# Projections as products of two scaled 16-bit parts, and score blocks of the second attention issued two pairs in a row

## The chip, the cores and the metric

The kernel runs on one core of a Trainium2 chip. The metric is the device time of one execution in microseconds (us), as the median of several executions. Engines are named as in the profile: PE (matrix products and transposes), DVE (vector), ACT (scalar, activation functions), POOL (GpSimd) and SP (issues DMAs). Each works through its own program in order and waits on semaphores where it needs another's result.

## The reference: what is computed

16 sequences of 512 tokens, model width 256, 16 heads of 16. Embedding and positions, then two attention layers with residuals. The first layer has a plain layer norm and four projections (q and v low-rank corrected and rescaled); its attention runs over the 16 sequences, for each of the 512 positions by itself. The second has per-sequence weights: a gate takes the two best of eight low-rank experts, and each of q, k, v, o uses main weight plus gated experts. Cut to what matters:

```python
h = take(emb, tokens) + pe
h = h + attn(layernorm(h))         # q, k, v, o projections of 256 x 256, softmax, heads of 16
x = layernorm(h); pooled = x.mean(axis=1)
gates, idx = softmax/top2 of relu(pooled @ gw1.T + gb1) @ gw2.T + gb2
# for each of q, k, v, o:  x @ Wm.T + sum_k gate_k * (x @ Vg.T * Sg) @ Ug.T + b
h = h + o(softmax(q k^T / sqrt(16)) v)
```

## The kernel before

The work is cut in 16 items of 512 tokens (in the first attention 32 positions of all sequences, whose scores are 128x128 blocks on a diagonal; in the second attention one sequence) and goes through setup(), attention(False), gating(), attention(True). Each attention is a software pipeline: while item n has its scores and softmax done, items n+1 to n+3 are prepared and item n-1 is projected out and stored. An item has 4 groups of 4 heads; a group has 4 blocks in the first attention and 16 in the second. A block is a score product (L513, or L515 in four pieces) and a max product (L523, L525) of another group, in the two halves of PE's rows, so that a pair runs at the same time. Scores go to one of two banks and are exponentiated by ACT (L684, "prob"); max products go to one of two banks and are reduced by DVE (L743, L745, "mf"). The reduced maxima are split in two f16 parts (L753, L754, "mh"), turned by PE (token m, L590), copied by DVE (L762, "mrow") and written by a DMA into the next score operands.

Around the blocks the steps are tokens in lists: `Phase.first_work` and `Phase.second_work` give the steps that belong to a group, and `Phase.tokens` deals them out between the blocks. Every engine goes through the same list and takes the tokens that it has a handler for, so the list is each engine's order. The tokens, with their engines:

- s and Ms, a block; pv (PE, L578 or L581), probabilities times values; x (PE L597, DVE L768 and L772): the context is turned into bank T, divided by its sum, and written into ctxn.
- ct0, ct1 (PE L606, ACT L713): ctxn turned into a bank and copied to ctxT. t0, t1 (PE L619, ACT L713): the same for the normalised rows xn, to hnT.
- q0, q1, k0, k1 (PE L630, ACT L699, DVE L779) and v0, v1, o0, o1 (PE L645, DVE L788, L799): projections with f32 weights W. All f32 products take two instructions. Each token of these is dealt out in two pieces.
- wq, wk, wv, wo (POOL L876 and L878, PE L656, DVE L808): the weight of an item. POOL scales the expert factors ("coef", then "uc"), PE multiplies, DVE adds the main weight and writes W.
- vc (POOL L862), value copies; rb (POOL L868), bias on the residual; pg (POOL L887), gather of embeddings by four indirect DMAs; pa (POOL L903), positions; pns, lns (DVE), statistics; nm (POOL L896, L898), inverse root; pna, lna (DVE L838), normalised rows xn and hnew; pl (PE L665, DVE L845), the mean for the gate.

Banks A and B hold all of the ct, t, q, k, v, o, w and pl results, bank T holds m and x: `bank_of` says which. A product into a bank waits until the last one in it has been read out.

## Time and profile before

| | us |
|---|---|
| median of 3 runs (lowest to highest) | 1954.32 (1951.69 to 1956.36) |
| profiled execution, own time | 1949.93 |
| its span | 1948.0 |
| PE busy | 1684.4 (86%) |
| DVE busy | 1344.8 (69%) |
| ACT busy | 1050.3 (54%) |
| POOL busy | 380.4 (20%) |

The first attention runs from about 104 to 728 us, gating and the second attention's start to 835, the second attention to 1935. Shares over the whole span mix these; a stage is read from a stretch of its own. The granted clock of PE is 0.943 of full in the mean.

### The profile page before, as it was taken

What the parts mean: (1) busy time and instruction counts of PE and PEld (TensorE: products, weight loads), DVE (VectorE), ACT (ScalarE), POOL (GpSimd) and SP (SyncE); (2) the same over time, 40 slices, a digit from 0 to 9 for tenths busy, and PEclk for the clock granted to TensorE, in tenths of its full rate; (3) what the DMA queues carried; (4) which work ended last, traced back from release to release, by engine and by line L of the source; (5) the groups of instructions that cost most, each with busy time, mean ns of one, the idle gap of its engine ahead of it and who ended that gap; (6) DMA issues with size and microseconds to landing.
All of it is one profiled execution on the core that took longest, in us unless ns stands there. A gap on an engine that the chain in (4) does not pass through costs nothing.

```text
span 1948.0 us, 38480 instructions
## 1 busy us (share of the span) xinstructions
PE 1684.4 (86%) x11671; PEld 761.4 (39%) x11671; DVE 1344.8 (69%) x2737; ACT 1050.3 (54%) x1692; POOL 380.4 (20%) x796
## 2 busy tenths in 40 slices
PE   1478888888888873689999999999999999999997
PEld 0245555555555542223333333333333333333332
DVE  3277776777766753577777777777777777777782
ACT  0144444444444441056666766667666666666675
POOL 3243233323333121101111101101111111110110
PEclk9779899898998996789999999999999999999999
DMA  4344545545554421212222222122112221222111
GB/s 116 103 154 150 168 148 158 157 143 162 158 150 151 131 93 41 86 44 64 65 70 68 73 71 66 58 79 73 60 62 73 68 70 58 67 73 78 54 45 33
DMA packets 173743, 182.27 MB, mean 94 GB/s; under 512 B 21184, under 2 KB 165480, under 8 KB 173680
## 3 DMA queue, kind: packets, MB, share of 16 engines
q1 hardware_dynamic: 169072, 172.02, 28.4%
q0 software_dynamic: 3072, 8.39, 1.6%
q10 hardware_dynamic: 1536, 1.05, 0.2%
q8 instruction: 36, 0.59, 0.1%
q14 instruction: 27, 0.22, 0.0%
HBM read 96.20 MB, written 83.89 MB: 92 GB/s over the span
## 4 chain that ended last, share of the span: by engine, by line
PE 42%; DVE 9%; issue 4%; ACT 3%; DMA 0%; DVEq 0%; SPq 0%; ACTq 0%
PE ctxp L578 10%; PE sc L513 9%; DVE mf L743 7%; PE bankB L630 3%; PE bankA L630 3%; PE mx L523 3%; PE bankB L645 3%; PE bankA L645 3%; ACT prob L684 2%; PE bankT L597 1%; PE bankB L656 1%; PE bankA L656 1%; ACT part_k L699 1%; DVE mrow L762 1%; PE bankA L619 1%
## 5 line engine op out<-in xcount | busy, mean ns | idle before, releaser
L684 ACT ACTIVATE prob<-sc,expscale_f 128x512 f32<-128x512 f32 x1024 | 669.5, 688 | 362.4 <-PE sc L513 337.6
L743 DVE TENSOR_REDUCE mf<-mx 128x1 f32<-128x512 f32 x1024 | 663.4, 681 | 113.4 <-PE mx L523 111.6
L523 PE MATMUL mx<-kstack,qstack 56*128 56x512 f16 x1024 | 378.0, 394 | 19.3 <-DVE mf L743 12.1
L513 PE MATMUL sc<-qstack,kstack 58*128 58x512 f16 x1024 | 367.3, 387 | 24.4 <-ACT prob L684 18.3
L684 ACT ACTIVATE prob<-sc,expscale_a 128x512 f32<-128x512 f32 x256 | 171.1, 687 | 231.3 <-PE sc L515 196.3
L578 PE MATMUL ctxp<-prob,vp 128*32 128x512 f32 x2048 | 276.1, 611 | 0.8 <-ACT prob L684 0.8
L513 PEld LDWEIGHTS sc<-qstack,kstack 58*128 58x128 f16 x1024 | 86.3, 93 | 350.4 <-ACT prob L684 211.1
L745 DVE TENSOR_REDUCE mf<-mx 128x4 f32<-128x512 f32 x256 | 170.4, 676 | 18.8 <-PE mx L525 18.2
L862 POOL COPY vp<-vs 128x64 f32<-128x64 f32 x512 | 93.1, 234 | 435.0 <-DVE vs L788 340.9
L868 POOL TENSOR_TENSOR res<-res,bias_fo 128x1024 f32<-128x1024 f32 x16 | 37.7, 2355 | 584.5 <-DMA res<-h_rows 584.5
L630 PE MATMUL bankA<-hnT,w_q 128*128 128x512 f32 x256 | 141.5, 648 | 2.5 <-ACT hnT L713 1.8
L630 PE MATMUL bankB<-hnT,w_k 128*128 128x512 f32 x256 | 132.2, 620 | 0.0
L597 PE MATMUL bankT<-ident,ctxS 128*128 128x128 f32 x512 | 86.7, 294 | 52.1 <-DVE mrow L762 38.8
L523 PEld LDWEIGHTS mx<-kstack,qstack 56*128 56x128 f16 x1024 | 86.7, 93 | 107.7 <-DVE mf L743 105.4
L515 PE MATMUL sc<-qstack,kstack 58*128 58x128 f16 x1024 | 105.5, 228 | 17.9 <-DVE mf L745 8.9
L525 PE MATMUL mx<-kstack,qstack 56*128 56x128 f16 x1024 | 106.3, 228 | 3.2 <-DVE mf L745 3.1
L515 PEld LDWEIGHTS sc<-qstack,kstack 58*128 58x128 f16 x1024 | 59.9, 98 | 95.8 <-issue 70.4
L597 PEld LDWEIGHTS bankT<-ident,ctxS 128*128 128x128 f32 x512 | 57.8, 147 | 97.7 <-DVE mrow L762 48.0
L692 ACT COPY ctxS<-ctxp 128x512 f32<-128x512 f32 x128 | 75.1, 587 | 30.4 <-PE ctxp L581 27.6
L645 PE MATMUL bankB<-w_o,ctxT 128*128 128x256 f32 x256 | 83.2, 468 | 6.4 <-ACT ctxT L713 5.7
L619 PE MATMUL bankA<-ident,xn 128*128 128x128 f32 x128 | 25.7, 336 | 64.4 <-DVE xn L838 48.6
L887 POOL DMA_INDIRECT emb_t<-in_emb,idx_t x64 | 63.6, 994 | 84.7 <-DMA idx_t<-in_tokens 46.4
(206 smaller groups left out, 2056.2 us busy)
## 6 DMA issues: line engine op xcount, KB each, us to landing
kstack<-k_stack SPq DMA_DIRECT2D x256, 96.0 KB, 2.3
qstack<-q_stack SPq DMA_DIRECT2D x256, 96.0 KB, 2.3
q_stack<-part_q SPq DMA_DIRECT2D x64, 256.0 KB, 2.2
k_stack<-part_k SPq DMA_DIRECT2D x64, 256.0 KB, 2.4
res<-h_rows SPq DMA_DIRECT2D x32, 512.0 KB, 3.8
pe_t<-in_c_pe SPq DMA_DIRECT2D x16, 512.0 KB, 4.2
h_rows<-emb_t SPq DMA_DIRECT2D x16, 512.0 KB, 2.7
q_stack<-part_q SPq DMA_DIRECT2D x64, 128.0 KB, 2.1
```

What stands on the lines that cost most here:

```text
L513: return mm(to[:], kstack[rows, g, jj, t * P:(t + 1) * P], qstack[rows, g, jj, :], start=True, stop=True)
L515: return mm(to[:, cols], kstack[rows, g, jj, cols], qstack[rows, g, jj, cols], start=True, stop=True)
L523: return mm(to[:], qstack[rows, g, jj, t * P:(t + 1) * P], kstack[rows, g, jj, :], start=True, stop=True)
L525: return mm(to[:, cols], qstack[rows, g, jj, cols], kstack[rows, g, jj, cols], start=True, stop=True)
L578: last = mm(ctxp[32 * j:32 * j + 32, :], vp[:, step, h, :], prob[:, at + j, :], start=(step == 0), stop=(step == ph.steps - 1))
L597: last = nc.tensor.transpose(bank["T"][:, i * P:(i + 1) * P], ctxS[:, i * P:(i + 1) * P], ident[:])
L630: last = mm(bank[ph.bank_of[kind]][:], W[a][:, kc, c * P:(c + 1) * P], hnT[:, kc, :], start=(kc == 0), stop=(kc == KC - 1))
L645: last = mm(bank[ph.bank_of[kind]][:, piece * D:(piece + 1) * D], src[:, kc, i * P:(i + 1) * P], W[a][:, kc, :], start=(kc == 0), stop=(kc ...
L684: nc.scalar.activation(prob[:, at, :], sc[k % 2][:], ACT.Exp, scale=expscale[fam][:, 0:1]).then_inc(s["exp_done"], 1)
L743: ins = nc.vector.tensor_reduce(mf[:, t, j:j + 1], mx[k % 2][:], AX.X, ALU.max, negate=True)
L745: ins = nc.vector.tensor_reduce(mf[:, :, j], mx[k % 2][:].rearrange("p (i q) -> p i q", i=NT), AX.X, ALU.max, negate=True)
L862: ins = nc.gpsimd.tensor_copy(vp[:, i, g * GH:(g + 1) * GH, 0:HD], vs[:, i, g * 64:(g + 1) * 64].rearrange("p (j e) -> p j e", j=GH))
```

## The change

Each projection's f32 product becomes three f16 products: weight and operand are each split in a high f16 part and a low f16 part (what is left), and high x high, high x low, low x high are accumulated. The weights are scaled by a power of two (`fit`) so that the parts fit f16, and the scaling is undone in the exponential's scale and in the residual add (`unfit`).

The parts are made by new steps. In the first attention, xs and hs: ACT copies the high half of xn or hnew, POOL subtracts the low half (128x1024), and ct, t and pl use these. cs: POOL casts and subtracts a group's part of ctxn (128x256). In the second attention, wsq, wsk, wsv, wso: POOL casts and subtracts an item's weight (128x512). The bank transposes take eight f16 instructions in place of four f32, and ACT's copies of them are 128x1024 f16. The normalised rows go to DRAM already split. Gating and setup bound and scale four weights instead of two. Several steps are dealt out elsewhere, and in the second attention other steps come only after every second block (`run_of_blocks`), so that two score/max pairs stand in a row.

```diff
+PRODUCTS = ((0, 0), (0, 1), (1, 0))
+        self.run_of_blocks = 2 if second else 1
...
-            items.append(("wo", n, 0))
+            items += [("wo", n, 0), ("wso", n, 0)]
             if have(n + 1) and n >= 0:
-                items.append(("wv", n + 1, 0))
+                items += [("wv", n + 1, 0), ("wsv", n + 1, 0)]
...
         if g == 3:
+            if have(n + 2):
+                items += [("wq", n + 2, 0), ("wk", n + 2, 0)]
             items.append(("ct0", n, 0))
+            if have(n + 2):
+                items += [("wsq", n + 2, 0), ("wsk", n + 2, 0)]
...
-            turned = [("x", *before)] if have(before[0]) else []
+            turned = [("x", *before), ("cs", *before)] if have(before[0]) else []
...
-                if k >= 1:
+                if k % self.run_of_blocks == self.run_of_blocks - 1:
...
-                        last = mm(bank[ph.bank_of[kind]][:], W[a][:, kc, c * P:(c + 1) * P], hnT[:, kc, :], start=(kc == 0), stop=(kc == KC - 1))
+                        for i, (of_w, of_x) in enumerate(PRODUCTS):
+                            last = mm(bank[ph.bank_of[kind]][:], Wh[a][:, kc, of_w, c * P:(c + 1) * P], hnT[:, kc, of_x, :],
+                                      start=(kc == 0 and i == 0), stop=(kc == KC - 1 and i == 2))
...
+                def split_context(m, value, g):
+                    cols = slice(g * 64, g * 64 + 64)
+                    low = slice(D + g * 64, D + g * 64 + 64)
+                    hold(pool, free["T"], value(use("x", g)))
+                    if not isinstance(m, int) or m > 0:
+                        hold(pool, ready[ph.bank_of[f"ct{g // 2}"]], value(lambda m: ph.use[f"ct{g // 2}", m - 1, 0]))
+                    nc.gpsimd.tensor_copy(ctxh[:, :, cols], ctxn[:, :, cols]).then_inc(s["ctx_high"], 1)
+                    hold(pool, s["ctx_high"], value(lambda m: slot(m, g) + 1))
+                    nc.gpsimd.tensor_tensor(ctxh[:, :, low], ctxn[:, :, cols], ctxh[:, :, cols], ALU.subtract).then_inc(s["ctx_split"], 1)
...
+                def split_weights(a):
+                    def f(m, value, _):
+                        hold(pool, free[ph.bank_of["w" + a]], value(use("w" + a)))
+                        nc.gpsimd.tensor_copy(Wh[a][:, :, 0, :], W[a][:]).then_inc(s["w_high"], 1)
+                        hold(pool, s["w_high"], value(lambda m: split_count(m, a)))
+                        nc.gpsimd.tensor_tensor(Wh[a][:, :, 1, :], W[a][:], Wh[a][:, :, 0, :], ALU.subtract).then_inc(s["w_split"], 1)
...
-                for i, a in enumerate("qk"):
+                for i, a in enumerate("qkvo"):
```

POOL in the loop of the second attention, before: a row of scalings, then the residual, then two more scalings. In brackets is what an instruction waits for; "bankB_ready" is PE's product into bank B, "bankB_free" its read-out.

```order
L876 COPY coef_o<-coef 128x1 [waits f_bankB_ready]
L878 TENSOR_SCALAR uc_o<-uall_o,coef_o 128x256 [waits f_coef_ready]
L876 COPY coef_v<-coef 128x1 [waits f_bankA_ready]
L878 TENSOR_SCALAR uc_v<-uall_v,coef_v 128x256 [waits f_coef_ready]
L868 TENSOR_TENSOR res<-res,bias_fo 128x1024 [waits f_d_res]
L876 COPY coef_q<-coef 128x1 [waits f_bankA_ready]
L878 TENSOR_SCALAR uc_q<-uall_q,coef_q 128x256 [waits f_coef_ready]
L876 COPY coef_k<-coef 128x1 [waits f_bankB_ready]
L878 TENSOR_SCALAR uc_k<-uall_k,coef_k 128x256 [waits f_coef_ready]
```

No instruction here waits for DVE.

The same place on POOL after.

```order
L919 COPY coef_o<-coef 128x1 [waits f_bankB_ready]
L921 TENSOR_SCALAR uc_o<-uall_o,coef_o 128x256 [waits f_coef_ready]
L946 CAST wh_o<-w_o 128x2x256 [waits f_bankB_free]
L948 TENSOR_TENSOR wh_o<-w_o,wh_o 128x2x256 [waits f_w_high]
L919 COPY coef_v<-coef 128x1 [waits f_bankA_ready]
L921 TENSOR_SCALAR uc_v<-uall_v,coef_v 128x256 [waits f_coef_ready]
...
L919 COPY coef_q<-coef 128x1 [waits f_bankA_ready]
L921 TENSOR_SCALAR uc_q<-uall_q,coef_q 128x256 [waits f_coef_ready]
L939 CAST ctxh<-ctxn 128x4x64 [waits f_bankA_ready,f_bankT_free]
L941 TENSOR_TENSOR ctxh<-ctxn,ctxh 128x4x64 [waits f_ctx_high]
L919 COPY coef_k<-coef 128x1 [waits f_bankB_ready]
L921 TENSOR_SCALAR uc_k<-uall_k,coef_k 128x256 [waits f_coef_ready]
```

Splits have come between uc_o and uc_v, and between uc_q and uc_k; uc_v and uc_k moved behind them.

PE in the second attention after, group 1, from the product with uc_o to the one with uc_v.

```order
L683 MATMUL bankB<-uc_o,vall_o 128x256 [waits f_uc_ready,f_bankB_free]
L683 MATMUL bankB<-uc_o,vall_o 128x256
L531 MATMUL sc<-qstack,kstack 128x512 [waits f_exp_done]
L541 MATMUL mx<-kstack,qstack 128x512 [waits f_max_done]
L531 MATMUL sc<-qstack,kstack 128x512 [waits f_exp_done]
L541 MATMUL mx<-kstack,qstack 128x512 [waits f_max_done]
L596 MATMUL ctxp<-prob,vp 32x512 [waits f_exp_done]
L596 MATMUL ctxp<-prob,vp 32x512 x3
L683 MATMUL bankA<-uc_v,vall_v 128x256 [waits f_uc_ready,f_bankA_free]
```

Two score/max pairs and one pv stand between the two products, and both pieces of uc_o's now stand in a row.

POOL in the loop of the first attention, before: the root, the residual, the gathers, positions, values.

```order
L896 TENSOR_SCALAR padded<-aggr 128x8 [waits a_chain]
L898 TENSOR_TENSOR root<-padded,minus_half 128x8 [waits a_var_ready]
L868 TENSOR_TENSOR res<-res,bias_ao 128x1024 [waits a_d_res]
L887 DMA emb_t<-in_emb,idx_t 128x256 [waits a_d_h0,a_xn_ready,a_d_idx]
L887 DMA emb_t<-in_emb,idx_t 128x256 x3
L903 TENSOR_TENSOR emb_t<-emb_t,pe_t 128x1024 [waits a_d_pe,a_d_x]
L862 COPY vp<-vs 128x4x16 [waits a_pv_done,a_bankB_free]
```

Only the residual stands between the root and the gathers.

The same place on POOL after.

```order
L965 TENSOR_TENSOR root<-padded,minus_half 128x8 [waits a_var_ready]
L939 CAST ctxh<-ctxn 128x4x64 [waits a_bankB_ready,a_bankT_free]
L941 TENSOR_TENSOR ctxh<-ctxn,ctxh 128x4x64 [waits a_ctx_high]
L954 TENSOR_TENSOR xh<-xn,xh 128x4x256 [waits a_xn_high]
...
L911 TENSOR_TENSOR res<-res,bias_ao 128x1024 [waits a_d_res]
L939 CAST ctxh<-ctxn 128x4x64 [waits a_bankA_ready,a_bankT_free]
L941 TENSOR_TENSOR ctxh<-ctxn,ctxh 128x4x64 [waits a_ctx_high]
L954 TENSOR_TENSOR hnewh<-hnew,hnewh 128x4x256 [waits a_hnew_high]
L930 DMA emb_t<-in_emb,idx_t 128x256 [waits a_d_h0,a_xn_ready,a_d_idx]
```

Five splits (one of the context is left out) have come between the root and the gathers, each with a wait of its own for DVE or ACT.

## Rows read from the trace of the kernel before

**Rows 1.** Busy time by engine in a stretch of each attention; times from the start.

```profile
core 0: us, PE busy (x) PEld busy (x) DVE busy (x) ACT busy (x) POOL busy (x), PEclk, DMA share, GB/s
500.00:550.00 50.00, 43.76 (x436) 26.91 (x435) 32.70 (x77) 20.87 (x33) 19.13 (x42) 0.90 0.51 153
1300.00:1350.00 50.00, 48.95 (x267) 18.46 (x266) 37.40 (x68) 33.47 (x55) 4.97 (x20) 1.00 0.21 66
```

**Rows 2.** Line L868, once per item: durations, first and last start.

```profile
L868 POOL TENSOR_TENSOR res<-res,bias_ao x16: 2357/2378/2539, 126.9 to 718.9; 128x1024 f32<-128x1024 f32 x16
L868 POOL TENSOR_TENSOR res<-res,bias_fo x16: 2347/2354/2365, 872.0 to 1912.8; 128x1024 f32<-128x1024 f32 x16
```

**Rows 3.** Timeline of PE, second attention: start, us, engine, line, operation.

```profile
1050.61 0.39 PE L513 MATMUL sc<-qstack,kstack 58*128 58x512 f16 x1
...
1050.93 1.12 PE L630 MATMUL bankA<-hnT,w_q 128*128 128x512 f32 x2
...
1051.99 0.39 PE L513 MATMUL sc<-qstack,kstack 58*128 58x512 f16 x1
...
1052.53 1.12 PE L630 MATMUL bankA<-hnT,w_q 128*128 128x512 f32 x2
...
1064.75 1.13 PE L645 MATMUL bankB<-w_o,ctxT 128*128 128x256 f32 x4
...
1065.81 0.39 PE L513 MATMUL sc<-qstack,kstack 58*128 58x512 f16 x1
```

**Rows 4.** Timeline of PE, first attention, projections.

```profile
488.48 1.99 PE L645 MATMUL bankB<-w_v,hnT 128*128 128x256 f32 x8
...
501.13 1.98 PE L630 MATMUL bankA<-hnT,w_q 128*128 128x512 f32 x4
...
510.67 3.44 PE L645 MATMUL bankB<-w_o,ctxT 128*128 128x256 f32 x8 [0.34 <-ACT ctxT L713]
```

**Rows 5.** Timeline of POOL, second attention, group 1.

```profile
1044.61 0.19 POOL L876 COPY coef_o<-coef 128x1 f32 x1
...
1044.99 0.92 POOL L878 TENSOR_SCALAR uc_o<-uall_o,coef_o 128x256 f32<-128x256 f32 x1 [0.20 <-POOL coef_o L876]
...
1045.86 0.19 POOL L876 COPY coef_v<-coef 128x1 f32 x1
...
1046.25 0.92 POOL L878 TENSOR_SCALAR uc_v<-uall_v,coef_v 128x256 f32<-128x256 f32 x1 [0.20 <-POOL coef_v L876]
```

**Rows 6.** Timeline of PE and DVE: a weight's add, and a turn with its normalisation.

```profile
1039.83 0.38 PE L656 MATMUL bankA<-uc_q,vall_q 128*128 128x256 f32 x1
...
1040.25 0.69 DVE L808 TENSOR_TENSOR w_q<-bankA,main_q 128x512 f32<-128x512 f32 x1 [0.90 <-PE bankA L656]
...
1048.01 0.65 PE L597 MATMUL bankT<-ident,ctxS 128*128 128x128 f32 x4
...
1049.53 0.42 DVE L772 TENSOR_TENSOR ctxn<-bankT,rden 128x256 f32<-128x256 f32 x1 [0.15 <-DVE rden L768]
```

**Rows 7.** Timeline of POOL, first attention, over one item.

```profile
491.33 2.40 POOL L868 TENSOR_TENSOR res<-res,bias_ao 128x1024 f32<-128x1024 f32 x1 [9.06 <-DMA res<-h_rows]
...
520.82 1.68 POOL L898 TENSOR_TENSOR root<-padded,minus_half 128x8 f32<-128x8 f32 x1 [0.18 <-POOL padded L896]
531.55 2.43 POOL L868 TENSOR_TENSOR res<-res,bias_ao 128x1024 f32<-128x1024 f32 x1 [9.05 <-DMA res<-h_rows]
535.75 1.11 POOL L887 DMA_INDIRECT emb_t<-in_emb,idx_t  x1 [1.77 <-DVE xn L838]
...
544.39 2.34 POOL L903 TENSOR_TENSOR emb_t<-emb_t,pe_t 128x1024 f32<-128x1024 f32 x1 [3.79 <-DMA emb_t<-in_emb,idx_t]
546.68 2.17 POOL L862 COPY vp<-vs 128x64 f32<-128x64 f32 x12
```

**Rows 8.** Timeline of DVE, first attention: normalised rows, residual add, statistics.

```profile
491.12 3.42 DVE L838 TENSOR_SCALAR xn<-emb_t,aggr,root 128x256 f32<-128x256 f32 x4
...
516.11 0.69 DVE L799 TENSOR_TENSOR hout<-bankA,res 128x512 f32<-128x512 f32 x1 [1.19 <-PE bankA L645]
...
519.78 0.41 DVE L824 BATCH_NORM_AGGREGATE aggr<-stats_ln 128x2 f32<-128x6 f32 x4 [0.15 <-DVE stats_ln L821]
...
538.33 1.46 DVE L838 TENSOR_SCALAR hnew<-hout,aggr,root 128x256 f32<-128x256 f32 x4
```

**Rows 9.** Timeline of ACT in gating: a square, a weight's scaling.

```profile
752.33 0.63 ACT L1100 ACTIVATE spare<-main_q 128x512 f32<-128x512 f32 x1
...
764.90 0.72 ACT L1103 ACTIVATE main_q<-main_q,fit_f 128x512 f32<-128x512 f32 x1 [9.36 <-DVE sall L1046]
```

**Rows 10.** Stretches around two falls of the granted clock, columns as in rows 1.

```profile
507.70:511.10 3.40, 2.04 (x18) 1.43 (x19) 3.01 (x13) 1.76 (x3) 2.36 (x14) 0.99 0.98 347
511.10:514.50 3.40, 3.40 (x10) 2.65 (x9) 1.21 (x5) 0.10 (x1) 0.00 (x0) 0.51 0.05 20
...
1412.20:1415.60 3.40, 3.40 (x16) 0.85 (x8) 1.12 (x3) 1.13 (x3) 0.00 (x0) 0.50 0.33 102
```

More of the change, by code:

```diff
@@ L127, in first_work @@
                 late.append(("s2", n - 1, 0))
-            if have(n + 2):
-                items += [(x, n + 2, 0) for x in ("q0", "k0")]
             if have(n + 1):
@@ L162, in second_work @@
             if have(n + 2):
-                items += [(x, n + 2, 0) for x in ("t0", "t1", "wq", "wk")]
+                items += [("t0", n + 2, 0), ("t1", n + 2, 0)]
         return items, late
@@ L478, in attention @@
         uc_count = lambda m, a: uc_order.index((a, m)) + 1
+        split_order = [(kind[2], m) for n in range(-1, ITEMS + 1) for kind, m, _ in ph.tokens(n) if kind in ("wsq", "wsk", "wsv", "wso")]
+        split_count = lambda m, a: split_order.index((a, m)) + 1
         def hold(eng, semaphore, count):
@@ L638, in f @@
                             before_use(pe, value, kind)
-                            if kind == "v0" and second:
-                                read_out(value, kind, "wv")
+                            if half == 0 and second:
+                                pe.wait_ge(s["w_split"], value(lambda m: split_count(m, a)))
                             if kind == "o0":
-                                read_out(value, kind, "ct0", "ct1", *(["wo"] if second else []))
+                                read_out(value, kind, "ct0", "ct1")
                         i = 2 * half + piece
                         for kc in range(KC):
-                            last = mm(bank[ph.bank_of[kind]][:, piece * D:(piece + 1) * D], src[:, kc, i * P:(i + 1) * P], W[a][:, kc, :],
-                                      start=(kc == 0), stop=(kc == KC - 1))
+                            for no, (of_w, of_x) in enumerate(PRODUCTS):
+                                last = mm(bank[ph.bank_of[kind]][:, piece * D:(piece + 1) * D], src[:, kc, of_x, i * P:(i + 1) * P],
+                                          Wh[a][:, kc, of_w, :], start=(kc == 0 and no == 0), stop=(kc == KC - 1 and no == 2))
                         if piece:
@@ L662, in pool_tokens @@
                     before_use(pe, value, "pl")
-                    pe.wait_ge(s["hnew_ready"], value(lambda m: m + 1))
+                    pe.wait_ge(s["hnew_split"], value(lambda m: m + 1))
                     for i in range(NT):
-                        last = mm(bank[ph.bank_of["pl"]][0:BATCH, 0:D], mean_sel[:], hnew[:, i, :], start=(i == 0), stop=(i == NT - 1))
+                        for part_no in range(2):
+                            last = mm(bank[ph.bank_of["pl"]][0:BATCH, 0:D], mean_h[:], hnewh[:, i, part_no * D:(part_no + 1) * D],
+                                      start=(i == 0 and part_no == 0), stop=(i == NT - 1 and part_no == 1))
                     last.then_inc(ready[ph.bank_of["pl"]], 1)
@@ L712, in f, with high_rows @@
                             act.wait_ge(ready[ph.bank_of["o1"]], value(lambda m: ph.use["o1", m - 1, 0]))
-                        nc.scalar.copy(to, bank[ph.bank_of[kind]][:]).then_inc(free[ph.bank_of[kind]], 1)
+                        nc.scalar.copy(to.rearrange("p a t -> p (a t)"), bank[ph.bank_of[kind]][:].bitcast(F16)).then_inc(free[ph.bank_of[kind]], 1)
                     return f
-                ph.run(act, dict(s=exponent, md=max_rows, pv=copy_context, q0=high_part("q", 0), k0=high_part("k", 0), q1=high_part("q", 1),
-                                 k1=high_part("k", 1), t0=copy_bank("t0", hnT[:, 0, :]), t1=copy_bank("t1", hnT[:, 1, :]),
-                                 ct0=copy_bank("ct0", ctxT[:, 0, :]), ct1=copy_bank("ct1", ctxT[:, 1, :])))
+                def high_rows(src, dst, made, done, freed):
+                    def f(m, value, _):
+                        act.wait_ge(s[made], value(lambda m: m + 1))
+                        if not isinstance(m, int) or m > 0:
+                            for semaphore, count in freed:
+                                act.wait_ge(semaphore, value(lambda m: count(m - 1)))
+                        nc.scalar.copy(dst[:, :, 0:D], src[:]).then_inc(s[done], 1)
+                    return f
+                more = {} if second else dict(
+                    xs=high_rows(xn, xh, "xn_ready", "xn_high", [(ready[ph.bank_of["t1"]], lambda m: ph.use["t1", m, 0])]),
+                    hs=high_rows(hnew, hnewh, "hnew_ready", "hnew_high", [(ready[ph.bank_of["pl"]], lambda m: ph.use["pl", m, 0]),
+                                                                         (d_out2, lambda m: 16 * (m + 1))]))
+                ph.run(act, more | dict(s=exponent, md=max_rows, pv=copy_context, q0=high_part("q", 0), k0=high_part("k", 0), q1=high_part("q", 1),
+                                 k1=high_part("k", 1), t0=copy_bank("t0", hnT[:, 0]), t1=copy_bank("t1", hnT[:, 1]),
+                                 ct0=copy_bank("ct0", ctxT[:, 0]), ct1=copy_bank("ct1", ctxT[:, 1])))
             piece = {"q0": 1, "k0": 2, "q1": 3, "k1": 4}
@@ L1074, in _ @@
                 pe.wait_ge(s_f, 1)
[L1075 removed]
+                nc.tensor.matmul(sc[1][:, 0:8], ones[:], bound[:].rearrange("p s a -> p (s a)"), start=True, stop=True).then_inc(s_e, 1)
                 for c in range(KC):
```

190 lines of the change are left out of this document (111 added, 79 removed).

## Prediction

> **What bounds the kernel now.** I first read the busy shares in stretches of time [rows 1]. In the first attention PE is busy 43.76 of 50 us, in the second 48.95 of 50, and no other engine comes near that (DVE 32.70 and 37.40, ACT 20.87 and 33.47, POOL 19.13 and 4.97). So a microsecond off PE's own program is worth most of a microsecond in the second attention; in the first, PE already waits for others for 6 us in 50. The residual add on POOL marks the items [rows 2]: 592.0 us for 15 intervals in the first attention (39.5 per item), 1040.8 for 15 in the second (69.4).
>
> **What the change takes off PE.** I read what an instruction occupies from start to start, since PE's ends are modelled. In [rows 3] a single score/max pair takes 1050.61 to 1050.93, 0.32 us; two pairs in a row 1051.99 to 1052.53, 0.54. So 512 columns of f16 cost 0.22, and each new run of pairs 0.10 on top. A f32 piece of a q or k projection (two instructions) takes 1050.93 to 1051.99, 1.06; one of o (four instructions) 1064.75 to 1065.81, also 1.06. Three f16 products in its place: 3 x 0.22 and 0.10 to 0.14 for the first weight load, 0.78. With 8 pieces of q and k and 8 of v and o per item this is 16 x 0.28 = 4.5 us. Two pairs in a row make 30 runs of pairs where 42 were: 12 x 0.10 = 1.2. The bank transposes become 8 f16 ones instead of 4 f32, which I count at nothing: PE runs through them either way, and what they cost without that cover is their wait for the bank, below. Together about 5.8 us per item of the second attention, and 4.2 in the first, by the same count on [rows 4] (q 1.98 for four instructions, o 1.99 for eight, at full clock).
>
> **What it adds on POOL.** Casts and subtractions of 256 to 1024 columns. The trace has no POOL cast. Its nearest rows are a copy of 64 columns (2.17 for twelve, 0.18 each) and a scaling of 256 columns (0.92) [rows 5, 7]; for the subtraction the two-input add of 1024 columns, 2.40 [rows 7], so 2.3 ns per column. I take 0.4 for a cast of 256 columns, 0.6 for 512, and 0.65 and 1.25 for the subtractions: split_context ("cs") 1.25 with its handshake, split_weights ("ws") 2.1. Bounds of a cast are 0.18 and 0.92 (256), 0.18 and 1.84 (512).
>
> **Second attention, group 1.** Before, POOL computes coef_o, uc_o, coef_v, uc_v in a row [rows 5]. Now the split of w_o stands between uc_o and coef_v, and it waits for DVE's add of w_o, which waits for PE's product with uc_o. PE comes to uc_v after two pairs and one pv, 0.54 + 1.0 = 1.54 us. The other way round it takes 0.2 + 0.69 for the add (start 1040.25 behind a product that ends at 1040.21, [rows 6]), 2.1 for the split and 0.2 + 0.2 + 0.92 for uc_v [rows 5]: 4.3. PE stands still for 4.3 - 1.54, 2.8 to 2.9 us. Queued behind its wait are all score and max products of the group, so ACT and DVE run dry too.
>
> **Second attention, group 3.** POOL now has uc_q, the split of the context, uc_k. The split waits for DVE's ctxn, which follows PE's turn of the context: 1048.01 to 1049.95 is 1.94 [rows 6]. Then 1.25 for the split and 1.3 for uc_k, 4.5. PE reaches uc_k after the turn (0.62) and two pairs (0.54): a stall of 3.3.
>
> **Second attention, the rest.** ct0 now stands right behind the product with uc_k in the same bank and waits for DVE's add, 0.9; the copies of t0, t1, ct0, ct1 on ACT double (128x1024 f16 for 128x512 f32), of which I put 0.7 on the path. Costs 2.9 + 3.3 + 1.6 = 7.8, savings 5.8: **+2.0 per item, +32 for 16**.
>
> **First attention.** Here the wait is a loop through POOL, which works in order. I follow one item from the end of its value copies (time 0), with [rows 4, 7, 8]: context split 1.25, turn 0.6, a copy of twice the width 1.0, o0 and o1 in f16 2.6, residual add 0.69, handshakes 1.0: 7.2. From the add (ends 516.80) the statistics end at 520.19, so 10.6 here; the root (to 522.50) is at 12.9. DVE then has the context's normalisation, reductions of six blocks and the rest of k1 ahead of xn, 5.1: xn starts at 15.7. xn 1.4, ACT's high half 1.2, POOL's low half 2.4, context split 1.25, residual add 2.4: 24.4. The next context split waits for DVE, which by the same count has its ctxn ready at 26.5 (2.0 of it because xn, 1.46 for hnew's like shape alone, took 3.42 beside POOL's add). Split and low half of hnew: 30.4. Four gathers 4.9 (535.75 to 540.6), their landing 3.8 to 4.4, positions 2.35, value copies 2.17: **43.9**, where this item took 40.2 (the add at 491.33 to that at 531.55). PE's saving doesn't shorten the loop except in o0 and o1, counted. +3.7 x 15 = **+55**.
>
> On that contention, the Trainium skill ("SBUF — State Buffer", section "Who interferes with whom") says that VectorE with two SBUF inputs or in a two-port mode and GpSimd lock each other out for the whole instruction. The row of 3.42 beside 2.40 agrees in kind; biting at one more place per item of the first attention it would put 2.0 x 15 = 30 us on the sum, as an estimate.
>
> **Once.** Gating squares and scales four weights instead of two: seven more squares at 0.53 to 0.75 and two more scalings at 0.8, in a row on ACT [rows 9], about 6. The prologue of the second attention has five weights through product, add, 2.1 of split and the next uc in turn, about 8; setup and the first prologue 6. **+20**.
>
> **How the numbers follow.** 55 + 32 + 20 = 107 on the profiled execution's 1949.9, so 2057; the median of the runs lies 4.4 above it, so **2061 us**. Casts at their dear end add 0.5 per context and 1.2 per weight split on the path, 1.7 x 16 + 1.5 x 15 = 50 more; at the cheap end some 19 less. This main case, 2000 to 2110, has 0.45.
>
> *Covered waits (faster).* If the splits take less than PE's way to the next product (below 1.54 in group 1, 1.16 in group 3) or PE has queued work that I overlooked, the savings show: 69.4 - 4.6, and in the first attention 39.5 - 2.0 (its PE is not the whole bound). 1949.9 - 73 - 30 + 20 + 4.4 = 1871. For it speaks that PE is 98% busy in the second attention; against it that both waits close a ring through PE itself, so nothing earlier can be done ahead. 0.17.
>
> *One of the two.* Only the first attention's loop binds (1949.9 + 55 - 73 + 20 + 4.4 = 1956), or only the second's stalls (1949.9 - 30 + 32 + 20 + 4.4 = 1976). 0.18, split over faster 0.05, same 0.03, slower 0.10.
>
> *Half clock behind the new stalls (slower still).* After a stretch with PE busy 2.04 of 3.40 us, the granted clock fell to 0.51 for the next 3.4, and once in the second attention to 0.50 [rows 10]; that is 1.2 instead of 2.4 GHz. o0 then took 3.44 against 1.99 [rows 4], 1.45 more. If each of two new stalls per second item brings that, 1.45 x 32 = 46: 2107. It decides where a stall of 3 us comes on top of PE's usual short waits. 0.15. The Trainium skill ("TensorE: Matmul & The Clock Gate", section "HAM oscillation — how this bites in real kernels") describes this as a loop that stalls between bursts of matmuls and begins each burst throttled; by that rule, 2107 is the time.
>
> *The products aren't cheaper.* 256-column products of v and o might not hide their weight loads (0.10 each): 12 x 0.2 = 2.4 for 1.99. With q and k as above the saving in the second attention falls from 5.8 to 3, and o0, o1 lengthen the loop by 2: 2061 + 45 + 30, near 2135. 0.05.
>
> Chances: faster by over 0.2% (about what a measurement of this kernel can tell from no change) 0.17 + 0.05 = 0.22; within 0.03; slower 0.10 + 0.45 + 0.15 + 0.05 = 0.75. Where the time is slower, the range of that case is 1960 to 2140; the faster case holds 1850 to 1945 and is cut at 1900, which leaves out some 0.12 there and 0.06 above 2140.
>
> **What the profile after would show.** Right: PE idle for about 3 us ahead of the first product with uc_v and the second weight's uc_k, released by POOL's uc, once per item; items of some 71 us in the second and 43 in the first attention; PE busy under 90% of a second-attention stretch; f16 pieces at 0.78. Wrong: uc_v ready before PE asks (PE idle under 0.5 there), a POOL cast of 512 columns under 0.2, or items under 66 and 39 us; then the ring isn't closed and the faster case stands.

## The result, and the profile after

The changed kernel takes 2107.48 us (median of 4 runs, 2104.38 to 2115.64); the kernel before, in runs beside it, 1953.01. The ratio is 1.0805 (95% interval 1.0764 to 1.0846): slower by 154 us, where 107 were forecast.

Where the time went is read from the first and last exponential of each attention (ACT's line 713 after, 684 before). The rows are those lines' entries in the view of one source line; the first pair is before, the second after.

```profile
L684 ACT ACTIVATE prob<-sc,expscale_f x1024: 677/687/718, 835.3 to 1934.7; 128x512 f32<-128x512 f32 x171
L684 ACT ACTIVATE prob<-sc,expscale_a x256: 678/687/707, 104.4 to 727.3; 128x512 f32<-128x512 f32 x128
```

```profile
L713 ACT ACTIVATE prob<-sc,unfit_f x1024: 678/688/723, 913.6 to 2091.1; 128x512 f32<-128x512 f32 x171
L713 ACT ACTIVATE prob<-sc,unfit_a x256: 678/687/721, 111.6 to 774.1; 128x512 f32<-128x512 f32 x128
```

| stage (us) | before | after | more | forecast |
|---|---|---|---|---|
| to the first exponential | 104.4 | 111.6 | 7.2 | 6 |
| first attention | 622.9 | 662.5 | 39.6 | 55 |
| between the two | 108.0 | 139.5 | 31.5 | 14 |
| second attention | 1099.4 | 1177.5 | 78.1 | 32 |
| behind the last exponential | 13.3 | 16.4 | 3.1 | 0 |

The table is of the two profiled executions, which differ by 159.5 us. The same table for each experiment is what the sections below use. Kernels whose first attention is the same program (after, e1, e2, e6) lie between 657 and 663 there, so differences up to 6 us in that stage tell nothing; the second attention of e1, e4, e7, e10, e11 and e12, also one program, lies between 1074 and 1078. Busy time in the two stretches of [rows 1], after:

```profile
500.00:550.00 50.00, 35.66 (x486) 22.59 (x482) 34.98 (x86) 25.14 (x36) 23.03 (x36) 0.93 0.48 146
1300.00:1350.00 50.00, 43.15 (x254) 15.24 (x252) 35.80 (x66) 31.17 (x50) 14.66 (x21) 0.95 0.24 77
```

PE went from 43.76 to 35.66 and from 48.95 to 43.15 of 50 us, and the items still became longer: the time that PE was relieved of is idle now. What PE waits for in the second attention (view of waits, 1028 to 1933 us, 12 items: us in total, times, longest):

```profile
PE bankB L683 <- POOL uc_k L921: 40.3, 12, 3.4
PE bankA L683 <- POOL uc_v L921: 30.8, 12, 2.6
PE sc L531 <- ACT prob L713: 14.5, 28, 0.7
PE bankB L640 <- DVE vs L830: 13.5, 12, 1.1
PE bankB L625 <- DVE w_k L852: 9.4, 12, 0.8
```

The first two are the two stalls of the prediction, once per item each, 3.36 and 2.57 us in the mean (3.3 and 2.8 to 2.9 forecast). One of them on the timeline, with POOL's side:

```profile
1117.77 0.38 PE L531 MATMUL sc<-qstack,kstack 58*128 58x512 f16 x1
1121.55 0.70 PE L683 MATMUL bankB<-uc_k,vall_k 128*128 128x256 f32 x2 [3.40 <-POOL uc_k L921]
...
1124.37 1.22 PE L683 MATMUL bankB<-uc_k,vall_k 128*128 128x256 f32 x2
1126.38 1.04 PE L625 MATMUL bankB<-identh,ctxh 128*128 128x128 f16 x8 [0.78 <-DVE w_k L852]
```

```profile
1118.98 0.40 POOL L939 CAST ctxh<-ctxn 128x256 f16<-128x256 f32 x1 [10.14 <-DVE ctxn L814]
1119.57 0.67 POOL L941 TENSOR_TENSOR ctxh<-ctxn,ctxh 128x256 f16<-128x256 f32 x1 [0.18 <-POOL ctxh L939]
1120.18 0.19 POOL L919 COPY coef_k<-coef 128x1 f32 x1
1120.57 0.92 POOL L921 TENSOR_SCALAR uc_k<-uall_k,coef_k 128x256 f32<-128x256 f32 x1 [0.21 <-POOL coef_k L919]
```

POOL had been idle for 10.14 us before the split, waiting for DVE's ctxn; uc_k, which waits for nothing new, stood behind it. The same product takes 0.70 us at 1121.55 and 1.22 at 1124.37: behind the stall the clock falls. In stretches, columns as in rows 1:

```profile
1109.50:1118.00 8.50, 8.50 (x49) 2.80 (x46) 7.43 (x15) 5.74 (x11) 0.00 (x0) 1.00 0.32 105
1118.00:1123.10 5.10, 1.70 (x12) 0.57 (x14) 2.14 (x5) 1.65 (x3) 3.54 (x6) 0.99 0.20 58
1123.10:1129.90 6.80, 6.02 (x30) 2.34 (x24) 2.81 (x5) 3.03 (x5) 2.06 (x3) 0.51 0.00 0
```

Granted is 1.00, then 0.99 while PE stands still, then 0.51 (1.2 of 2.4 GHz) for 6.8 us. In other items there are two shorter stretches at 0.50, one behind each stall, as here behind the product with uc_v that starts at 1243.96:

```profile
1239.00:1245.90 6.90, 4.29 (x24) 1.38 (x22) 3.58 (x7) 2.72 (x5) 2.81 (x4) 1.00 0.22 76
1245.90:1249.30 3.40, 3.40 (x18) 0.97 (x20) 2.61 (x6) 1.87 (x4) 1.43 (x2) 0.50 0.55 153
```

In the loop (13 items) the clock falls behind every stall at uc_k and behind 8 of the 13 at uc_v, for 109 us in all. Before, it fell three times in this attention, at 855.8, 1412.2 and 1657.9, for 3.4 us each; the row at 1412.20 is one of them [rows 10].

### The profile page after: what moved, and what is told of

It reads as the page before. It is cut to its first block, busy times and chain, and to the rows that moved or that the text cites. A ratio compares the mean times of both kernels' runs of the same rounds, so it can differ in the third digit from the quotient of the medians.

```text
span 2107.5 us, 42299 instructions
## 1 busy us (share of the span) xinstructions
PE 1592.8 (76%) x12951; PEld 718.5 (34%) x12951; DVE 1347.1 (64%) x2744; ACT 1129.5 (54%) x1745; POOL 692.5 (33%) x1212
## 4 chain that ended last, share of the span: by engine, by line
PE 40%; DVE 6%; issue 5%; ACT 5%; POOL 3%; DMA 1%; ACTq 0%; SPq 0%; POOLq 0%; DVEq 0%
PE ctxp L596 11%; PE sc L531 9%; PE mx L541 6%; ACT prob L713 4%; DVE mf L785 3%; PE bankA L655 2%; PE bankA L672 2%; PE bankA L683 2%; PE bankB L655 2%; PE bankB L672 2%; PE bankB L683 2%; POOL uc_k L921 1%; POOL uc_v L921 1%; PE bankB L625 1%; PE bankT L615 1%
## 5 line engine op out<-in xcount | busy, mean ns | idle before, releaser
L713 ACT ACTIVATE prob<-sc,unfit_f 128x512 f32<-128x512 f32 x1024 | 646.0, 687 | 327.7 <-PE sc L531 322.4
L785 DVE TENSOR_REDUCE mf<-mx 128x1 f32<-128x512 f32 x1024 | 650.7, 681 | 190.7 <-PE mx L541 187.8
L713 ACT ACTIVATE prob<-sc,unfit_a 128x512 f32<-128x512 f32 x256 | 172.4, 688 | 224.4 <-PE sc L533 201.2
L596 PE MATMUL ctxp<-prob,vp 128*32 128x512 f32 x2048 | 291.3, 643 | 1.2 <-ACT prob L713 1.2
L939 POOL CAST ctxh<-ctxn 128x256 f16<-128x256 f32 x128 | 50.9, 397 | 642.0 <-DVE ctxn L814 642.0
L531 PEld LDWEIGHTS sc<-qstack,kstack 58*128 58x128 f16 x1024 | 78.6, 94 | 260.2 <-ACT prob L713 174.3
L655 PE MATMUL bankA<-hnT,wh_q 128*128 128x512 f16 x384 | 115.3, 431 | 15.9 <-ACT hnT L742 14.9
L541 PEld LDWEIGHTS mx<-kstack,qstack 56*128 56x128 f16 x1024 | 82.5, 94 | 101.5 <-DVE mf L785 95.3
L655 PE MATMUL bankB<-hnT,wh_k 128*128 128x512 f16 x384 | 103.5, 410 | 0.0
L941 POOL TENSOR_TENSOR ctxh<-ctxn,ctxh 128x256 f16<-128x256 f32 x128 | 85.7, 670 | 19.2 <-POOL ctxh L939 16.0
L533 PEld LDWEIGHTS sc<-qstack,kstack 58*128 58x128 f16 x1024 | 58.8, 96 | 79.2 <-issue 48.3
L640 PE MATMUL bankA<-identh,xh 128*128 128x128 f16 x256 | 21.2, 230 | 75.7 <-POOL xh L954 57.9
```

The source lines that it names most:

```text
L531: return mm(to[:], kstack[rows, g, jj, t * P:(t + 1) * P], qstack[rows, g, jj, :], start=True, stop=True)
L533: return mm(to[:, cols], kstack[rows, g, jj, cols], qstack[rows, g, jj, cols], start=True, stop=True)
L541: return mm(to[:], qstack[rows, g, jj, t * P:(t + 1) * P], kstack[rows, g, jj, :], start=True, stop=True)
L596: last = mm(ctxp[32 * j:32 * j + 32, :], vp[:, step, h, :], prob[:, at + j, :], start=(step == 0), stop=(step == ph.steps - 1))
L655: last = mm(bank[ph.bank_of[kind]][:], Wh[a][:, kc, of_w, c * P:(c + 1) * P], hnT[:, kc, of_x, :], start=(kc == 0 and i == 0), stop=(kc == ...
L713: nc.scalar.activation(prob[:, at, :], sc[k % 2][:], ACT.Exp, scale=unfit[fam][:, 0:1]).then_inc(s["exp_done"], 1)
```

## Experiments

The theory after the result had three parts: POOL's order makes the stalls, the stalls bring the half clock, and POOL's order is also the loop of the first attention. The rival to each was that something else ends at the same place and the saving would not show. All ratios are to the kernel before, run on the same chip.

**e1, the scalings ahead of the splits.** POOL alone takes its tokens in another order:

```diff
+        if self.second and n >= 0:
+            for kind, first, behind in (("wv", "wso", "wo"), ("wk", "cs", "wq")):
+                kinds = [tok[0] for tok in tokens]
+                if kind in kinds and behind in kinds and first in kinds[kinds.index(behind):kinds.index(kind)]:
+                    tok = tokens.pop(kinds.index(kind))
+                    tokens.insert(kinds.index(first, kinds.index(behind)), tok)
...
-                ph.run(pool, h)
+                ph.run(pool, h, ph.pool_order)
```

> POOL alone changes its order, from the third item on every item: uc_v goes ahead of the split of w_o, uc_k ahead of the split of the context; every other engine's order stays. Theory (the POOL order makes the two stalls of 2.6 and 3.4 us, and the second one brings about 7 us at half clock): both stalls fall under 0.5 us, the half clock goes, an item of the second attention falls from 75.2 to 66 to 68 us, the time from 2107 to 1975 to 2000. Rival (the weights' own chain of product, add, split is the bound): the stalls only move to the waits for DVE's add and for the split weight, an item stays above 72, the time above 2055.

Measured: 2003.16 us, ratio 1.0286 (1.0246 to 1.0326). Both waits are gone from the list, and between 1000 and 1955 us the clock doesn't fall at all. The largest waits that remain (1000 to 1850 us, 12 or 13 items):

```profile
PE bankB L651 <- DVE vs L841: 13.5, 12, 1.1
PE sc L542 <- ACT prob L724: 13.2, 28, 0.7
PE bankB L636 <- DVE w_k L863: 9.4, 12, 0.8
PE mx L552 <- DVE mf L796: 4.8, 22, 0.3
```

```profile
L724 ACT ACTIVATE prob<-sc,unfit_f x1024: 677/687/721, 907.8 to 1983.8; 128x512 f32<-128x512 f32 x171
```

The second attention takes 1076.0 instead of 1177.5. So the order of two instructions on POOL costs 101.5 us of the 154; the theory's first part is shown, and the weights' own chain is not what made the stalls. But with the stalls gone the stage is only 23.4 us faster than before, 1.5 per item.

**e2, PE busy while it waits.** Ahead of the two waits PE multiplies a constant into the bank that the awaited product overwrites:

```diff
                             before_use(pe, value, "w" + a)
+                            if not isinstance(m, int):
+                                for _ in range(dict(v=40, k=54).get(a, 0)):
+                                    mm(bank[ph.bank_of["w" + a]][:, 0:P], identh[:], identh[:], start=True, stop=True)
                             pe.wait_ge(s["uc_ready"], value(lambda m: uc_count(m, a)))
```

> Both stalls stay as long as they are, but PE spends them on 40 and 54 f16 products of 128 columns into the bank that the awaited product then overwrites (13 items of the loop). Theory (the half clock behind the stall at uc_k costs about 2.8 us per item): the granted clock stays at full, 2.8 x 13 = 36 us are gained, 2071. Rival (after the stall ACT and DVE are behind, PE's clock doesn't matter): the same time, 2107 within 8, or longer by what the extra products delay.

Measured: 2083.49 us, ratio 1.0714 (1.0667 to 1.076). The stretch over a stall and the one behind it:

```profile
1107.50:1117.50 10.00, 9.47 (x92) 5.08 (x92) 5.64 (x11) 3.80 (x6) 3.84 (x6) 1.00 0.27 82
1117.50:1124.30 6.80, 5.68 (x46) 2.78 (x46) 3.77 (x7) 3.48 (x6) 1.77 (x2) 1.00 0.00 0
```

The clock stays at 1.00 behind the stall, and the second attention takes 1153.5, 24.0 less than after, with the product with uc_k as late as it was. The medians of the whole kernels also differ by 24.0; by the two ratios, taken on two chips, it is 18, with about 12 us to either side. So the half clock is real and costs about 24 / 13 = 1.85 us per item, two thirds of the 2.8 expected: half the speed of PE for 6.8 us is not half the speed of the item. ACT's exponentials took 0.69 us in the mean in both kernels.

**e3, the gathers earlier.** On POOL alone, in the first attention, the gathers (pg) go right behind the low half of xn (xs):

```diff
+        if not self.second and n >= 0:
+            kinds = [tok[0] for tok in tokens]
+            if "pg" in kinds and "xs" in kinds:
+                tok = tokens.pop(kinds.index("pg"))
+                tokens.insert(kinds.index("xs") + 1, tok)
```

> POOL alone changes its order in the first attention: the four gathers go from behind the low half of hnew to behind the low half of xn, so that their landing lies beside other work; every other engine's order stays. Theory (the first attention is a loop through POOL's order): the 3.3 us of waiting for the gathers go, and what stands behind it on POOL starts about 5 us earlier; 40 to 75 us less in all, 2032 to 2067. Rival (the first attention is bound by PE and DVE in turn, POOL only looks busy): within 10 us of 2107.

Measured: 2123.5 us, ratio 1.0902 (1.086 to 1.0944): 1% slower than after, neither theory nor rival. POOL no longer waits for the landing, and ct1 no longer waits for POOL. But the context split that ct0 needs now stands behind the gathers, and ct1 waits for q1's read-out, 23.1 us in all where it had waited 31.1 for POOL and DVE together (view of waits, 216 to 768 us):

```profile
PE bankB L635 <- POOL ctxh L951: 27.1, 11, 2.5
PE bankA L635 <- DVE part_q L831: 23.1, 12, 2.0
```

**e4, both orders.** The edits of e1 and e3 together.

> Both changes of POOL's order together. Theory: the gains add up, 2107 - 107 to 132 - 40 to 75, that is 1900 to 1960, level with or faster than the kernel before. Rival (one or both orders don't bind): the larger of the two gains alone, above 1975.

Measured: 2020.54 us, ratio 1.0374 (1.0332 to 1.0417): e1's gain less e3's loss, 17 us above e1. They add, with the sign that e3 had.

**e5, pairs alone.** The kernel before, with

```diff
-                if k >= 1:
+                if k % 2 == 1 or not self.second and k >= 1:
```

> The kernel before with one part of the change alone: in the second attention steps stand only behind every second block, so that two score/max pairs stand in a row (30 runs of pairs per item where 42 were). Theory (each new run of pairs costs PE 0.10 us, and PE is the bound): 12 x 0.10 x 16 = 19 us less than before, ratio 0.990. Rival (the second pair of a run waits for ACT and DVE to give its banks back, so nothing lands): within 4 us of before; or slower, where a run of two asks for two exponentials at once.

Measured: 1939.76 us, ratio 0.9962 (0.9937 to 0.9987). The second attention takes 1089.2, 10.2 less than before, 0.64 us per item where 1.2 were counted. The whole kernel gains 7 us in the median, 0.4%. This part of the change is a small gain, about half of what was counted for it, and this kernel is faster than both.

**e6, no pairs in a row, on e1.**

```diff
-        self.run_of_blocks = 2 if second else 1
+        self.run_of_blocks = 1
```

> The kernel of e1 (POOL's scalings ahead of the splits) without two pairs in a row: in the second attention steps may stand behind every block again. Theory (0.10 us per new run): 19 us slower than e1, ratio to before 1.038. Rival (the runs of two wait for their banks): as fast as e1 or faster, ratio 1.02 to 1.03.

Measured: 2018.67 us, ratio 1.0359 (1.0296 to 1.0422); the second attention takes 1085.4, 9.4 more than e1. The same 0.6 us per item from the other side, so half of the rate of 0.10 per run lands. (The whole kernel is 15.5 us slower than e1, but 4.4 of these lie in the first attention, which is one program in both.)

**e7, q1 and the context split, on e1.** In the first attention q1 goes back behind o1, and POOL splits the last group's context ahead of the value copies:

```diff
-                items += [("q1", n + 1, 0)] if have(n + 1) else []
...
-                items += [(x, n + 1, 0) for x in (("k1",) if n >= 1 else ("q1", "k1"))]
+                items += [("q1", n + 1, 0), ("k1", n + 1, 0)]
...
+                at = tokens.index(("cs", n - 1, 3)) + 1
+                tokens[at:at] = [("vc", n, i) for i in range(4)]
```

> The kernel of e1 with two changes in the first attention: q1 back behind o1 as before the change, and on POOL the context split of the last group ahead of the value copies. So ct1 waits neither for q1's read-out nor for POOL's copies, both of which held it about 2 us. Theory (the first attention is one chain through PE, ACT and POOL, and each wait of PE in it counts): 2 x 15 = 30 us less than e1, ratio to before 1.013. Rival (another wait ends within a few tenths of these): within 8 us of e1.

Measured: 1999.68 us, ratio 1.0253 (1.0192 to 1.0314): the first attention takes 652.5 instead of 658.5, 6 where 30 were expected, at the edge of that stage's spread. PE now comes to ct1 earlier by the time of q1 and waits there 2.3 us for the split, itself waiting for DVE's ctxn. The rival holds.

**e8, one product of three, on e1.** Only high x high is computed; the two products with low parts are left out, their operands are still made.

```diff
-                        for i, (of_w, of_x) in enumerate(PRODUCTS):
+                        for i, (of_w, of_x) in enumerate(PRODUCTS[:1]):
...
-                            for no, (of_w, of_x) in enumerate(PRODUCTS):
+                            for no, (of_w, of_x) in enumerate(PRODUCTS[:1]):
```

> The kernel of e1 with only the high x high product of the three in every projection (the two products with low parts are left out; the parts are still made). That takes 32 products of 512 columns or the like off PE per item in each attention, 7.0 us per item at 0.22. Theory (PE's own program is the bound of the second attention once the stalls are gone): 5 to 7 us per item there and 3 to 4 in the first, 130 to 170 us less than e1. Rival (ACT and DVE, with their handing back of banks, pace most groups): less than a third of it, 0 to 50 us less than e1.

Measured: 1956.42 us, ratio 1.0049 (1.0024 to 1.0074), 46 us less than e1, within the rival's range. The second attention falls from 1076.0 to 1034.8: 2.6 us per item for 7.0 counted off PE. In stretches of about one item there, e1 and then e8:

```profile
1100.00:1168.00 68.00, 64.03 (x406) 23.62 (x406) 52.71 (x96) 48.44 (x76) 20.33 (x42) 1.00 0.22 70
```

```profile
1100.00:1165.40 65.40, 59.00 (x364) 19.80 (x360) 52.40 (x97) 48.11 (x76) 20.69 (x41) 1.00 0.23 73
```

PE waits longer for what the score/max pairs need (view of waits, e8, 1000 to 1850 us; e1's are above):

```profile
PE sc L542 <- ACT prob L724: 29.7, 64, 0.9
PE bankB L651 <- DVE vs L841: 20.5, 13, 1.6
PE mx L552 <- DVE mf L796: 14.9, 48, 0.4
```

The first attention doesn't fall at all (668.1 against 658.5), and PE's clock sinks there. After, and then e8:

```profile
300.00:700.00 400.00, 279.46 (x3687) 178.56 (x3684) 268.92 (x636) 197.69 (x278) 202.04 (x317) 0.93 0.46 142
```

```profile
300.00:700.00 400.00, 269.12 (x3186) 171.33 (x3187) 263.64 (x628) 190.89 (x272) 195.51 (x307) 0.70 0.46 141
```

With fewer products, at a granted clock of 0.70 in the mean against 0.93, PE is busy 269 us of 400 where it was 279. The smaller program and the lower clock about cancel, so this run doesn't tell whether PE's speed holds the first attention; it shows that products taken off PE bring nothing there.

**e9, copies of the old width, on e1.** ACT copies the high half of each turned bank alone; the products use the weight's low part twice where the operand's low part stood, so low parts of the operands are left out.

```diff
-PRODUCTS = ((0, 0), (0, 1), (1, 0))
+PRODUCTS = ((0, 0), (1, 0), (1, 0))
...
-                        nc.scalar.copy(to.rearrange("p a t -> p (a t)"), bank[ph.bank_of[kind]][:].bitcast(F16)).then_inc(free[ph.bank_of[kind]], 1)
+                        nc.scalar.copy(to[:, 0, :], bank[ph.bank_of[kind]][:].bitcast(F16)[:, 0:TOK]).then_inc(free[ph.bank_of[kind]], 1)
```

> The kernel of e1 with ACT's four copies of turned rows per item back at the old width: 128x512 f16, the high part alone (the low part of the operand is left out of the products, which use the weight's low part twice in its place, so the number of products stays). Theory (the first attention is held by hand-overs of banks A and B, and ACT's doubled copies lengthen three or four of them by 0.4 us each): 1.2 to 1.7 us per item in the first attention and 0.4 to 0.8 in the second, 25 to 40 us less than e1, ratio to before 1.009 to 1.016. Rival (another engine ends later at these places): within 8 us of e1.

Measured: 1994.01 us, ratio 1.0229 (1.0198 to 1.0261). That is 9 us less than e1, near the rival, but not by the rival's reason. The second attention gains 18.5 (1057.5), 1.2 per item and more than expected; PE's wait for the exponentials falls there from 13.2 to 8.1 us (1000 to 1800 us). The first is 12 us longer (670.8), and ct1's wait for POOL's split there rises from 20.4 to 61.4 us over the same stretch (216 to 750 us). The doubled copies are a cost of the second attention; in the first, what they leave is waited for at POOL.

**e10, hnew's high half later, on e1.** On ACT, in the first attention, from ahead of ct0's copy to just ahead of t1's:

```diff
+        if not self.second and n >= 0 and "hs" in kinds and "t1" in kinds[kinds.index("hs"):]:
+            tok = tokens.pop(kinds.index("hs"))
+            tokens.insert(kinds.index("t1"), tok)
```

 

> The kernel of e1 with ACT's order changed in the first attention alone: the high half of hnew (1.04 us) goes from ahead of the copy of ct0's turn to just ahead of the copy of t1's, so that the bank t1 waits for is read out a microsecond earlier. Theory (t1's wait of 1.9 us is for ACT's queue, and it stands in the chain): the wait falls to about 1 us, 0.5 to 0.9 us per item, 8 to 13 us less than e1. Rival: the copy of t1's turn is late by the same microsecond and q0 waits instead, within 4 us of e1.

Measured: 2048.66 us, ratio 1.0519 (1.0488 to 1.055), 45 us slower than e1, neither theory nor rival. The low half on POOL waits for it, and all of POOL's order moves:

```profile
508.13 2.12 POOL L974 TENSOR_TENSOR hnewh<-hnew,hnewh 128x1024 f16<-128x1024 f32 x1 [1.59 <-ACT hnewh L771]
510.42 1.11 POOL L950 DMA_INDIRECT emb_t<-in_emb,idx_t  x1 [0.16 <-issue]
...
519.54 2.33 POOL L990 TENSOR_TENSOR emb_t<-emb_t,pe_t 128x1024 f32<-128x1024 f32 x1 [4.25 <-DMA emb_t<-in_emb,idx_t]
521.82 2.17 POOL L925 COPY vp<-vs 128x64 f32<-128x64 f32 x12
523.94 0.39 POOL L959 CAST ctxh<-ctxn 128x256 f16<-128x256 f32 x1
```

```profile
525.33 1.01 PE L645 MATMUL bankA<-identh,ctxh 128*128 128x128 f16 x8 [7.34 <-POOL ctxh L961]
```

t1's wait fell (from 1.9 to 0.7), and ct1 waits 7.34 us for POOL. A wait of 1.6 us put into POOL's order made every item of the first attention 45.5 / 15 = 3.0 us longer (704.0). POOL's wait for the gathers' landing grew beside it, from 37.8 / 11 = 3.4 in e1 to 48.7 / 11 = 4.4 us; the two are 2.6 of the 3.0. So a delay in POOL's order lengthened the item by no less than itself: the loop through POOL that the prediction followed is there.

**e11, pl ahead of q0 and k0, on e1.**

```diff
-                items += [(x, n + 2, 0) for x in ("t0", "t1", "q0", "k0")]
+                items += [("t0", n + 2, 0), ("t1", n + 2, 0)]
             if n >= 1:
                 items.append(("pl", n - 1, 0))
...
+                items += [("q0", n + 2, 0), ("k0", n + 2, 0)]
```

> The kernel of e1 with one order of the change undone in the first attention: pl (the mean's product) ahead of q0 and k0 again, so that it doesn't wait in bank B for k0's read-out (1.57 us per item). Theory: 1 to 1.5 us per item, 15 to 22 us less than e1. Rival (pl then waits for POOL's low half of hnew instead, and holds q0 and k0 with it): as slow as e1 or slower by up to 30 us.

Measured: 2011.32 us, ratio 1.0318 (1.0288 to 1.0348), the first attention 670.9: no gain, 8 us slower than e1, the rival. pl waits 1.5 us for POOL's low half where it had waited 1.57 for k0's read-out.

**e12, the orders together, on e1.** Beside the edits of e7 and e10, in the prologue on POOL:

```diff
+                own = [tok for tok in tokens if tok[0] in ("wq", "wk", "wv") and tok[1] == m]
+                at = tokens.index(own[0])
+                tokens = [tok for tok in tokens if tok not in own]
+                tokens[at:at] = own
```

> The kernel of e1 with all orders that gained or looked free: q1 and the context split as in e7, the high half of hnew as in e10, and in the prologue of the second attention POOL's scalings of a weight group ahead of its splits. Theory: e7's 6 us, e10's 8 to 13, and in the prologue two waits of 4 us for uc_k and uc_v per first item, 8 to 12: 22 to 31 us less than e1, ratio 1.013 to 1.018; it doesn't reach the kernel before, since the first attention keeps most of its loss. Rival: the gains don't add, above 1.02.

Measured: 2002.8 us, ratio 1.0288 (1.0253 to 1.0324), the rival. By stage: the stretch between the attentions falls to 119.6 from 135.3, so the prologue's scalings behind splits cost 16 us; the first attention rises to 674.8, which is e10's loss again, part of it taken back by e7's order.

## Why the prediction held, and where its sizes were off

The main case, slower within 2000 to 2110, came true, close to its upper end. Its terms were 55, 32 and 20 us for the first attention, the second and what is done once; measured were 39.6, 78.1 and 41.8. That the first term was too large hides 15 us of what the others lacked, which is luck.

**The stalls of the second attention: right.** Place, releaser and length (2.57 and 3.36 against 2.8 to 2.9 and 3.3) came out, and so did the wait of ct0 (0.78 against 0.9). e1 shows that POOL's order is the cause. A cast of 256 columns took 0.40 and of 512 0.61, the subtractions 0.67 and 1.15, as estimated. The four new waits add up to (40.3 + 30.8 + 13.5 + 9.4) / 12 = 7.8 us per item, the sum that was forecast, but in part by luck: the prediction's last 0.7 was for ACT's wider copies, and the wait of 1.13 that stands in its place is t1's, for DVE's read-out of v in the same bank. In e6 t1 doesn't wait, and the stage is no shorter. What the wider copies cost is shown by e9, 1.2 per item.

**The rival of half clock behind a stall: came too, smaller, and beside the main case.** It stood as another case (2107 us) and was a part of this one. The clock falls behind both stalls (21 of 26 in the loop), and e2 prices it at 24 us, not 46. That the measured time equals the rival's 2107 is a coincidence of sizes.

**What PE saves: the step that failed.** The prediction had a f16 piece at 0.78 (0.67 to 0.76 measured), pairs at 0.10 per run, and let all 5.8 us per item land (its terms, 4.5 and 1.2, make 5.7), because PE was 98% busy. Taken without the stalls, e1, the stage gains 23.4 us; by the prediction 5.8 - 1.6 = 4.2 per item, 67 us. Those 44 us are nearly the whole miss of the stage (78 against 32), since the stalls and their half clock together cost 101.5 where 6.2 x 16 = 99 had been counted for the stalls alone.

Where the time went is seen when PE's instructions of eleven items from 1000 us on are counted from start to start, waits included. The projections take 16.95 us per item before and 12.0 in e1, 5.0 less where 4.5 were forecast, so their price was right. But the score/max pairs rise from 26.35 to 27.8, where 1.2 less was forecast, and the turns of xn from 1.2 to 2.4. In e8 the projections fall by another 5.5, to 6.5, and the pairs rise to 30.2; the stage gains 2.6. e5 and e6 show the same for the pairs: 0.6 of 1.2. One place in e1 shows why:

```profile
1101.78 0.39 PE L542 MATMUL sc<-qstack,kstack 58*128 58x512 f16 x1 [0.47 <-ACT prob L724]
...
1102.35 0.09 PEld L542 LDWEIGHTS sc<-qstack,kstack 58*128 58x128 f16 x1 [0.40 <-ACT prob L724]
1102.36 0.39 PE L542 MATMUL sc<-qstack,kstack 58*128 58x512 f16 x1
...
1102.75 1.06 PE L607 MATMUL ctxp<-prob,vp 128*32 128x512 f32 x8
```

Two pairs in a row start 0.58 apart here, where 0.22 had been counted from [rows 3]: with two score banks the next pair waits for the exponential of an earlier one, and ACT gives a bank back every 0.6 to 0.7 us. The 0.22 was the shortest case. Pairs that follow each other directly between 1000 and 1800 us start 0.47 apart in the mean before, 0.42 in e1 and 0.46 in e8. So where PE has less to do between blocks, the pairs stretch towards ACT's and DVE's pace, as e8's waits say too. The mean of 0.47 before says that PE was held at that pace there too, which its busy share of 98% didn't tell.

**The first attention: the loop is there, its effect was over-sized.** From the end of the value copies to the same point one item on, POOL took 535.82 to 578.91, 43.1 us against 43.9 forecast, and its parts agree within 2 us: the root ends at 14.8 (12.9), the low half of xn at 21.6 (20.7), the split behind DVE starts at 27.4 (26.5), the last gather ends at 35.7 (35.3). The 2.0 us that were in the sum because xn took 3.42 beside POOL's add didn't come there: each of the 64 pieces of xn took about 0.40 us after, where 14 were longer before, up to 2.60.

```profile
535.82 0.39 POOL L939 CAST ctxh<-ctxn 128x256 f16<-128x256 f32 x1
...
566.68 1.11 POOL L930 DMA_INDIRECT emb_t<-in_emb,idx_t  x1 [0.16 <-issue]
...
574.49 2.35 POOL L970 TENSOR_TENSOR emb_t<-emb_t,pe_t 128x1024 f32<-128x1024 f32 x1 [2.93 <-DMA emb_t<-in_emb,idx_t]
576.79 2.17 POOL L905 COPY vp<-vs 128x64 f32<-128x64 f32 x12
578.91 0.40 POOL L939 CAST ctxh<-ctxn 128x256 f16<-128x256 f32 x1
```

Items alternate in length, before and after. Their mean is 42.4 [rows 2 against the same line after: 132.9 to 768.3], as it was 39.5 before; 2.9 x 15 is 43. The prediction set its item against one of 40.2, a shorter one of the items before, which alternate between about 40.2 and 41.7. e10 shows that lengthening the loop lengthens the stage. Edits meant to shorten it brought little or a loss: e7 6 us less than e1, e9 12 more, e3 17 more than after, each with another wait in the old one's place (ct1 for q1's read-out or for POOL's split behind DVE's ctxn, ct0 for its split). That several chains end about as late is the likely reading, and is not shown; what makes the 40 us of this stage stays open, as no run broke them all.

**Once: under-sized, 20 against 42.** Seven squares and two scalings cost what was said; the rest is the prologue of the second attention, where every weight goes in turn through product, add, split and scaling, at a granted clock of 0.58 in the mean (830 to 913.6 us; 0.66 before, 785 to 835). e12 takes 16 us of it back by order alone.

**The other rivals:** covered waits and one of the two alone didn't come, as the stalls and the longer first attention are both there. Nor did products that aren't cheaper: v's pieces took 0.67 to 0.75 where f32 took 1.06. Of the signs, PE's busy share under 90% and the stalls came; an item of the second attention was 75.7 us, not 71.

## What to carry to other kernels

Before a step is put on an in-order engine, look at what stands behind it there: an instruction with all its inputs ready, queued behind one that waits, cost 100 us here, and moving two of them ahead gave it back without touching any other engine. A busy share of 98% doesn't mean that time taken off the engine lands: measure the rate by taking work away (5.5 us off per item, 2.6 gained), and look at how far the next engine's hand-back of buffers is. A price per instruction read at one place can be the shortest case; take the mean over many (0.22 there, 0.47 in the mean). A delay that shows in full (e10) doesn't promise that a shortening of the same chain shows (e7).

## Not expected of the hardware

PE kept the full clock through a wait when it was given products to do in it (1.00 behind the stall in e2, 0.51 in the kernel after), and the gain, 24 us, was had with no change to what it waited for. A stall of the same 2.59 us at uc_v was followed by half clock in some items (1243.96) and by full clock in others (1093.55), so what such a wait costs is read over many items, not off one. e2 took away about 99 of the 109 us at half clock and gained 24, a quarter of them.
